# A conditioned residual stack with a LoRA MLP: B of the LoRA staged in two buffers, SILU and the x3 copy moved ahead on ScalarE, the third gate product ahead of the down product

## The chip, the cores and the metric

The program runs on one NeuronCore of a Trainium2 chip. The metric is the device time of one execution in microseconds; of several runs the median counts. The engines are TensorE (PE), VectorE (DVE), ScalarE (ACT) and GpSimd (POOL); SP only issues DMAs. Each runs its own instructions in order, and they meet through semaphores.

## The reference

All is float32. x is (128, 32, 512): 128 sequences of 32 rows. Four layers each add to x; the last is the one that matters here:

```python
x = x + L0(x)                       # causal long convolution (S4D), masked by length
x = x + einsum('bct,bcd->bdt', x, W1[cond]);  x = x + einsum('bct,bcd->bdt', x, W2[cond])
# L3: SwiGLU MLP with a LoRA pair per sequence; H = 512, F = 1376, rank 16, scale 0.5
gate = x @ W_gate.T + 0.5 * (x @ A_gate[i].T) @ B_gate[i].T
up   = x @ W_up.T   + 0.5 * (x @ A_up[i].T)   @ B_up[i].T
act  = silu(gate) * up
x = x + act @ W_down.T + 0.5 * (act @ A_down[i].T) @ B_down[i].T
```

`i` and `cond` are drawn per sequence, so the rows of A and B and the mixing weights are gathered by index.

## The kernel before, in words

**Split in two halves.** Each float32 operand of a matmul is split into a high part, a rounded copy that ACT writes (`*_high`), and a low part, the rest, which POOL or DVE subtracts (`*_low`). A product takes three passes: high by high, high by low, low by high.

**Stages.** The convolution comes first and ends near 165 us of the trace. Then the MLP runs over NT = 32 tiles of 128 rows (four sequences each). The two tiles of a block differ by p = 0 or 1, which picks buffers. Block 0 and block 15 are written out; the 14 blocks between run in a hardware loop on each engine, so a loop pass is two tiles, p = 0 and then p = 1. At the start of each block SP fetches the indices of the next DMAs into registers (line 188, `entries`); no other engine does.

**One tile.** The 1376 columns of gate and up are done in three parts q = 0, 1, 2 (352, 512 and 512 columns, `PAIRS`). `chunk(p, q, u)` is 12 matmuls of x3 by the gate (u = 0) or up (u = 1) weights into a PSUM bank; the banks of a part are picked by (p + q) % 2. `lora_b(t, p, q)` adds the LoRA product with B's rows, `bst`, and needs B's high part from ACT (`b_high`, line 582) and low part from POOL (`b_low`, line 459). ACT then takes SILU of the gate bank (`silu`, line 593), DVE multiplies by up (`act_mul`, 853), TensorE turns the result (`a_turn`, 1007), ACT and DVE split it (`a_high` 598, `a_low` 858), and `down(t, p, q)` multiplies it by the down weights (1018). The down accumulators are drained by `out_sum` (879, 880), which raises `evac`. The third part of a tile is turned and multiplied in the next one. In the second half of a tile TensorE mixes the next tile's x (`mix`, line 960), ACT copies it (`x3_copy`, 558), and TensorE turns it (`x3_turn`, 966).

**B.** `braw` holds the raw rows of B for one part; `bst` has two slots, picked by (p + q) % 2. SP loads part q (`load_b`, line 339) once `b_low` of the part before has read `braw`, so of three loads one stands in the tile ahead and two in the tile itself. ACT's `b_high` waits for the load; SILU of the part before is behind it in ACT's row.

**The rest of SP's row.** x and xb of the next tile (315, 316), the rows of A (322), of the down A, `ad` (329), the mixing weights (267), the store of the last tile (353) and the down B, bd (347). On POOL the tile begins with `x_sum` (440), x plus xb of the next tile; `b_low(t, 1)` comes behind it. All orders are written out by hand in `tile_io`, `tile_lows`, `tile_act`, `tile_dve` and `tile_pe`.

Of the kernel before, what the change touches and what calls it, by code (L numbers as in the profile page):

```python
# [19 lines left out]
P = 128  # L20
# [49 lines left out]
def cond_resid_kernel(nc, xT, x, lens, idx, ssm, dskip, cst, cstp, w1t, w2, wall, ta, tad, tb, tbd, out):  # L70
# [8 lines left out]
    with ctx:  # L79
# [15 lines left out]
        def split_buffers(name, shape):  # L95
# [45 lines left out]


        mask = sb("mask", [P, GB * RANK])
        braw = sb("braw", [P, 4 * 2 * P])
        bst = sb("bst", [P, 2, 4 * 2 * P], F32R)
        bdraw = sb("bdraw", [P, T])
        bdst = sb("bdst", [P, T], F32R)
# [16 lines left out]
            a1 da dch ph ex tg kuv kps uhi thi usp0 usp1 usp2 usp3 tsp0 tsp1 tsp2 tsp3 whi wlo wlv y0 y1 y2 y3  # L164
            ev0 ev1 ev2 ev3 yst0 yst1 done wz msk
            xin xsum x1hi x1lo wbd x3mm x3n x3t x3hi x3lo
            ag aghi aglo ad adhi adlo b bhi blo bd bdhi bdlo
            bfree la tm tmt thi2 tlo2 gu silu mul att ahi alo td tdm tdt tdhi tdlo accd evac ost""".split() + [
            f"wl{n}" for n in range(NW)]
        s = {n: sem("s_" + n) for n in names}  # L170
# [58 lines left out]
        def b_view(p, q):  # L229
            n = PAIRS[q][1] - PAIRS[q][0]  # L230
            return bst[:, (p + q) % 2, 0:n * 2 * P].rearrange("p (u j f) -> p j u f", u=2, f=P)

        def b_from(q):
            n = PAIRS[q][1] - PAIRS[q][0]
            return braw[:, 0:n * 2 * P].rearrange("p (j u f) -> p j u f", u=2, f=P)

        block = ctx.enter_context(nc.Block())

# [2 lines left out]
        def _(sp):  # L241
# [83 lines left out]
            def load_ad(t, e, first=False):  # L325
                if not first:
                    sp.wait_ge(s["adlo"], t)
                for b in range(GB):
                    sp.dma_start(adraw[:, b * WAD:(b + 1) * WAD], tad[e[b]].rearrange("a p w -> (a p) w")  # L329
                                 ).then_inc(s["ad"], 16)  # L330

            def load_b(t, e, q, first=False):
                if not first:
                    sp.wait_ge(s["blo"], t * 3 + q)
                    sp.sem_inc(s["bfree"], 1)
                o, w = PAIRS[q][0] * 2 * P, (PAIRS[q][1] - PAIRS[q][0]) * 2 * P
                for b in range(GB):
                    rows = tb[e[b], :, o:o + w].rearrange("a k w -> (a k) w")
                    sp.dma_start(braw[b * 2 * RANK:(b + 1) * 2 * RANK, 0:w],  # L339
                                 rows.unsqueeze(1).to_broadcast([RANK, 2, w])).then_inc(s["b"], 16)  # L340

            def load_bd(t, e, first=False):
                if not first:
                    sp.wait_ge(s["bdlo"], t)
                for b in range(GB):
                    rows = tbd[e[b]].rearrange("a k w -> (a k) w")
                    sp.dma_start(bdraw[b * 2 * RANK:(b + 1) * 2 * RANK, :],  # L347
                                 rows.unsqueeze(1).to_broadcast([RANK, 2, T])).then_inc(s["bd"], 16)
# [4 lines left out]
                sp.dma_start(out[bass.ds(row, TN), :], outb[:]).then_inc(s["ost"], 16)  # L353

            def tile_io(t, p, here, there, mixes, first=False, last=False):
                load_b(t, here, 1)
                if not last:
                    load_x(t + 1)
                    load_ag(t + 1, there)
                    load_ad(t + 1, there)  # L360
                    load_wbd(t if not first else None, mixes, 1 - p)
                load_b(t, here, 2)
                if not last:
                    load_b(t + 1, there, 0)
                if not first:
                    store_out(t - 1)
                if not last:
                    load_bd(t + 1, there)

            def block_io(i, first=False, last=False):  # L370
                here = entries(SP, i, 0, NA, 0, BB)
                there = None if last else entries(SP, i + 1, 0, NA, 0, GB)
                mixes = entries(SP, i, 1, NCOND, GB, BB)
                after = None if last else entries(SP, i + 1, 1, NCOND, 0, GB)
                if first:
                    load_x(0, True)
# [16 lines left out]
        def _(pool):  # L393
# [58 lines left out]
            def ad_low(t, p):  # L452
                pool.wait_ge(s["adhi"], t + 1)
                sub(ad_view(wd_lo, p), ad_from(), ad_view(wd_hi, p).bitcast(F32), ALU.subtract).then_inc(s["adlo"], 1)

            def b_low(t, p, q):
                pool.wait_ge(s["bhi"], t * 3 + q + 1)
                v = b_view(p, q)
                sub(v, b_from(q), v.bitcast(F32), ALU.subtract).then_inc(s["blo"], 1)  # L459

            def bd_low(t):
                pool.wait_ge(s["bdhi"], t + 1)
                sub(bdst[:], bdraw[:], bdst[:].bitcast(F32), ALU.subtract).then_inc(s["bdlo"], 1)
# [9 lines left out]
            def tile_lows(t, p, last=False):  # L473
                if not last:
                    x_sum(t + 1)
                b_low(t, p, 1)
                if not last:
                    ag_low(t + 1)
                    x1_low(t + 1)
                b_low(t, p, 2)  # L480
                if not last:
                    ad_low(t + 1, 1 - p)
                bd_low(t)
                if not last:
                    b_low(t + 1, 1 - p, 0)

            with pool.Fori(0, NBLK - 1) as i:
                tile_lows(i * 2, 0)
# [6 lines left out]
        def _(act):  # L495
# [56 lines left out]
            def x1_high(t):  # L552
                act.wait_ge(s["xsum"], t + 1)
                copy(x1_hi[:], xa[:], ACT.Copy).then_inc(s["x1hi"], 1)

            def x3_copy(t, p):
                act.wait_ge(s["x3mm"], t + 1)
                copy(x3n[:, p, :], misc, ACT.Copy).then_inc(s["x3n"], 1)
# [17 lines left out]
                copy(ad_view(wd_hi, p), ad_from(), ACT.Copy).then_inc(s["adhi"], 1)  # L576

            def b_high(t, p, q, free=None):
                act.wait_ge(s["b"], (t * 3 + q + 1) * 16 * GB)
                if free is not None:  # L580
                    act.wait_ge(s["gu"], free)
                copy(b_view(p, q), b_from(q), ACT.Copy, scale=odd[:, 0:1]).then_inc(s["bhi"], 1)  # L582

            def bd_high(t, first=False):
                act.wait_ge(s["bd"], (t + 1) * 16 * GB)
# [30 lines left out]
            def tile_act(t, p, first=False, last=False):  # L616
                if not first:
                    silu(t - 1, 1 - p, 2)
                    a_high(t - 1, 2)
                t_high(t)  # L620
                b_high(t, p, 1, None if first else t * 3)
                if not last:
                    ag_high(t + 1)
                    x1_high(t + 1)
                silu(t, p, 0)
                if not first:
                    td_high(t - 1)
                a_high(t, 0)
                b_high(t, p, 2, t * 3 + 1)
                if not last:  # L630
                    ad_high(t + 1, 1 - p, None if first else t)
                bd_high(t, first)
                silu(t, p, 1)
                a_high(t, 1)
                if not last:
                    b_high(t + 1, 1 - p, 0, t * 3 + 2)
                    x3_copy(t + 1, 1 - p)
                    x3_high(t + 1)

            tile_act(0, 0, first=True)  # L640
# [278 lines left out]
        def _(pe):  # L919
# [119 lines left out]
            def tile_pe(t, p, first=False, last=False):  # L1039
                pe.wait_ge(s["x3lo"], t + 1)  # L1040
                pe.wait_ge(s["aglo"], t + 1)
                chunk(p, 0, 0).then_inc(s["la"], 1)
                if not first:
                    a_turn(t - 1, 2)
                chunk(p, 0, 1)
                t_turn(t)
                if not first:
                    down(t - 1, 1 - p, 2)
                pe.wait_ge(s["tlo2"], t + 1)
                lora_b(t, p, 0)  # L1050
# [115 lines left out]
```

## Time and profile before

| | |
|---|---|
| median of 3 runs | 1201.24 us (1197.15 to 1202.5) |
| the profiled execution | 1201.6 us, span from first to last instruction 1199.8 us |
| TensorE | 1058.5 us busy (88% of the span), 6080 matmuls |
| ScalarE | 435.4 us (36%) |
| GpSimd | 532.0 us (44%) |
| VectorE | 315.3 us (26%) |
| granted TensorE clock, mean | 0.977 of full speed |
| the 32 MLP tiles | from 172.4 us to the end |

Busy time is averaged over the convolution and the MLP. A matmul's end is modelled and overlaps the next, so TensorE is read by the starts of its matmuls; a number in square brackets at the end of a row is the idle time ahead of it and who ended it.

### The profile page before, as it was taken

The page shows a single profiled execution, that of the slowest core. Times are in us where ns is not written, and L with a number is a line of the kernel's source. Part 1 is how long each engine was busy: PE and PEld are TensorE (multiplying, and loading weights), DVE is VectorE, ACT ScalarE, POOL GpSimd, SP SyncE. Part 2 cuts the span into 40 slices and gives each one's busy share as a digit, 9 for nine tenths or more (in the row PEclk, how much of TensorE's full clock was granted, in tenths as well). Part 3 has the DMA queues.
Part 4 walks back from the last instruction along what each step waited for, and adds up shares of the span by engine and source line. Part 5 has one row for each costly group of instructions (what it writes and reads, how often), then busy time and mean ns, then how long its engine had stood idle before and what let it go on. Part 6 is the DMA issues. An engine that isn't in the chain of part 4 may idle for free.

```text
span 1199.8 us, 19134 instructions
## 1 busy us (share of the span) xinstructions
PE 1058.5 (88%) x6080; PEld 929.2 (77%) x6080; DVE 315.3 (26%) x552; ACT 435.4 (36%) x660; POOL 532.0 (44%) x339
## 2 busy tenths in 40 slices
PE   0167837999999999999999999999999999999998
PEld 0166726878788888888787888788888888888886
DVE  8946501212122121222221222122212121212222
ACT  3434314333342433333333333333333243333331
POOL 4545454444353444343544444454435354435441
PEclk9979968999999999999999999999999999999999
DMA  8078723333233323332423233332323333323321
GB/s 315 9 266 285 261 78 98 105 97 106 84 105 103 107 87 112 96 106 85 117 66 117 83 107 103 101 109 82 118 84 107 103 105 92 116 89 106 104 68 36
DMA packets 100921, 135.52 MB, mean 113 GB/s; under 512 B 26339, under 2 KB 59364, under 8 KB 100900
## 3 DMA queue, kind: packets, MB, share of 16 engines
q1 hardware_dynamic: 99380, 133.35, 36.0%
q10 hardware_dynamic: 1520, 1.92, 0.5%
q8 instruction: 10, 0.16, 0.1%
q14 instruction: 11, 0.09, 0.0%
HBM read 118.21 MB, written 16.99 MB: 113 GB/s over the span
## 4 chain that ended last, share of the span: by engine, by line
SPq 30%; PE 27%; issue 12%; POOL 11%; DMA 10%; ACT 6%; DVE 3%; DVEq 0%; ACTq 0%; POOLq 0%
SPq L339 13%; PE ps L976 12%; POOL bst L459 8%; DMA braw<-in_tb 8%; PE ps L1018 7%; SPq L188 6%; ACT bst L582 5%; PE ps L945 4%; SPq L347 3%; SPq L267 3%; SPq L322 2%; SPq L329 2%; PE ps L1007 1%; POOL wg_lo L411 1%; PE ps L986 1%
## 5 line engine op out<-in xcount | busy, mean ns | idle before, releaser
L459 POOL TENSOR_TENSOR bst<-braw,bst 128x1024 fp32r<-128x1024 f32 (+1 forms) x96 | 212.2, 2210 | 242.4 <-ACT bst L582 242.4
L976 PE MATMUL ps<-wg_hi,x_hi 128*128 128x512 f32 (+2 forms) x768 | 299.0, 389 | 1.7 <-DVE x_lo L835 1.7
L976 PE MATMUL ps<-wg_lo,x_hi 128*128 128x512 f32 (+2 forms) x768 | 293.0, 382 | 0.0
L976 PE MATMUL ps<-wg_hi,x_lo 128*128 128x512 f32 (+2 forms) x768 | 293.0, 382 | 0.0
L440 POOL TENSOR_TENSOR x_raw<-x_raw,xb 128x512 f32<-128x512 f32 x32 | 41.2, 1287 | 329.3 <-DMA xb<-in_x 329.3
L582 ACT ACTIVATE bst<-braw,odd 128x1024 fp32r<-128x1024 f32 (+1 forms) x96 | 103.6, 1079 | 174.1 <-DMA braw<-in_tb 173.8
L976 PEld LDWEIGHTS ps<-wg_hi,x_lo 128*128 128x128 f32 x768 | 146.0, 190 | 26.0
L976 PEld LDWEIGHTS ps<-wg_hi,x_hi 128*128 128x128 f32 x768 | 146.6, 191 | 23.2 <-issue 2.0
L976 PEld LDWEIGHTS ps<-wg_lo,x_hi 128*128 128x128 f32 x768 | 146.4, 191 | 20.9
L1018 PE MATMUL ps<-wd_hi,at_hi 128*128 128x288 f32 (+1 forms) x704 | 158.9, 307 | 1.8 <-DVE at_lo L858 1.4
L598 ACT ACTIVATE at_hi<-ps 128x512 fp32r<-128x512 f32 (+1 forms) x96 | 53.9, 562 | 278.3 <-PE ps L1007 277.4
L1018 PE MATMUL ps<-wd_hi,at_lo 128*128 128x288 f32 (+1 forms) x704 | 150.7, 296 | 0.0
L1018 PE MATMUL ps<-wd_lo,at_hi 128*128 128x288 f32 (+1 forms) x704 | 149.9, 294 | 0.0
L1018 PEld LDWEIGHTS ps<-wd_hi,at_hi 128*128 128x128 f32 (+1 forms) x704 | 111.5, 189 | 15.2 <-DVE outb L880 13.4
L1018 PEld LDWEIGHTS ps<-wd_lo,at_hi 128*128 128x128 f32 (+1 forms) x704 | 112.9, 188 | 0.0
L1018 PEld LDWEIGHTS ps<-wd_hi,at_lo 128*128 128x128 f32 (+1 forms) x704 | 112.8, 188 | 0.0
L853 DVE TENSOR_TENSOR act_t<-act_t,ps 128x512 f32<-128x512 f32 (+1 forms) x96 | 60.4, 629 | 185.1 <-ACT act_t L593 185.1
L858 DVE TENSOR_TENSOR at_lo<-ps,at_hi 128x512 fp32r<-128x512 f32 (+1 forms) x96 | 62.2, 647 | 138.4 <-ACT at_hi L598 138.4
L1007 PE MATMUL ps<-cs,act_t 128*128 128x128 f32 (+1 forms) x352 | 56.0, 278 | 31.3 <-DVE act_t L853 31.1
L1007 PEld LDWEIGHTS ps<-cs,act_t 128*128 128x128 f32 (+1 forms) x352 | 41.5, 140 | 48.8 <-DVE act_t L853 41.3
L986 PE MATMUL ps<-bst,t_hi 128*128 128x512 f32 (+1 forms) x192 | 71.1, 371 | 0.9 <-DVE t_lo L847 0.9
L986 PE MATMUL ps<-bst,t_lo 128*128 128x512 f32 (+1 forms) x192 | 70.7, 368 | 0.0
(138 smaller groups left out, 1273.8 us busy)
## 6 DMA issues: line engine op xcount, KB each, us to landing
braw<-in_tb SPq DMA_DIRECT2D x256, 128.0 KB, 2.7
braw<-in_tb SPq DMA_DIRECT2D x128, 96.0 KB, 2.4
adraw<-in_tad SPq DMA_DIRECT2D x128, 88.0 KB, 2.1
ur<-in_xT SPq DMA_DIRECT2D x16, 512.0 KB, 4.4
x1p<-yo SPq DMA_DIRECT2D x16, 512.0 KB, 3.3
x_raw<-x1p SPq DMA_DIRECT2D x32, 256.0 KB, 2.8
xb<-in_x SPq DMA_DIRECT2D x32, 256.0 KB, 3.0
agraw<-in_ta SPq DMA_DIRECT2D x128, 64.0 KB, 2.4
```

What stands on the lines that cost most here:

```text
L188: _, values = nc.values_load_multi_w_load_instructions(row, engines=(engine,), min_val=0, max_val=count - 1)
L339: sp.dma_start(braw[b * 2 * RANK:(b + 1) * 2 * RANK, 0:w], rows.unsqueeze(1).to_broadcast([RANK, 2, w])).then_inc(s["b"], 16)
L459: sub(v, b_from(q), v.bitcast(F32), ALU.subtract).then_inc(s["blo"], 1)
L582: copy(b_view(p, q), b_from(q), ACT.Copy, scale=odd[:, 0:1]).then_inc(s["bhi"], 1)
L598: copy(ats[0][:, 0:n * P], atp[:, 0:n * P], ACT.Copy).then_inc(s["ahi"], 1)
L853: tt(act_t[:, 0:w], act_t[:, 0:w], gub[2 * ((p + q) % 2) + 1][:, 0:w], ALU.mult).then_inc(s["mul"], 1)
L858: tt(ats[1][:, 0:n * P], atp[:, 0:n * P], ats[0][:, 0:n * P].bitcast(F32), ALU.subtract).then_inc(s["alo"], 1)
L945: last = mm(yp[k][:, c * P:T], us[a][:, k, c * P:(c + 1) * P], ts_[b][:, k, 0:T - c * P], start=(c == 0 and a + b == 0), stop=(c == KT - 1 ...
L976: last = mm(bank[:, 0:n], x3s[a][:, k, :], wgs[b][:, k, o:o + n], start=(k == 0 and a + b == 0), stop=False, skip_group_check=True)
L986: last = mm(gub[2 * ((p + q) % 2) + u][:, 0:w], ts2[a][:, u, :], bst[:, (p + q) % 2, u * n:u * n + w], start=False, stop=(a == 1), skip_gr ...
L1007: last = nc.tensor.transpose(atp[0:m, o:o + P], act_t[:, o:o + m], ident)
L1018: last = mm(acc[h], ats[a][0:m, (j - j0) * P:(j - j0 + 1) * P], wds[b][0:m, j, o:o + DH], start=(q == 0 and j == j0 and a + b == 0), stop= ...
```

## The change

1. `braw` gets a second slot, picked by (p + q) % 2 like `bst`, and its loads two semaphores, `b0` and `b1`. A load waits for `b_low` of two parts earlier instead of one.
2. SP's row (`tile_io`): parts 0 and 1 of the next tile's B are loaded in the tile ahead, part 2 in the tile itself. The row is now x, A, B(t,2), mixing weights, store, B(t+1,0), `ad`, B(t+1,1), bd. Before it was B(t,1), x, A, `ad`, mixing weights, B(t,2), B(t+1,0), store, bd.
3. ACT's row (`tile_act`): `silu(t,0)`, `td_high` and `a_high(t,0)` come ahead of the A and x1 roundings, `silu(t,1)` ahead of `ad_high`, `a_high(t,1)` and `x3_copy` ahead of `b_high(t+1,0)`, and `bd_high` behind that.
4. POOL's row: `b_low(t+1,0)` ahead of `bd_low(t)`.
5. TensorE's row: `chunk(p,2,0)` ahead of the waits for `evac` and `adlo` and of `down(t,0)`.

```diff
-        braw = sb("braw", [P, 4 * 2 * P])
+        braw = sb("braw", [P, 2, 4 * 2 * P])
...
-            def load_b(t, e, q, first=False):
-                if not first:
-                    sp.wait_ge(s["blo"], t * 3 + q)
+            def load_b(t, e, p, q, free=None):
+                if free is not None:
+                    sp.wait_ge(s["blo"], free)
                     sp.sem_inc(s["bfree"], 1)
...
             def tile_io(t, p, here, there, mixes, first=False, last=False):
-                load_b(t, here, 1)
                 if not last:
                     load_x(t + 1)
                     load_ag(t + 1, there)
+                load_b(t, here, p, 2, t * 3 + 1)
+                if not last:
+                    load_wbd(t if not first else None, mixes, 1 - p)
+                if not first:
+                    store_out(t - 1)
+                if not last:
+                    load_b(t + 1, there, 1 - p, 0, t * 3 + 2)
                     load_ad(t + 1, there)
-                    load_wbd(t if not first else None, mixes, 1 - p)
-                load_b(t, here, 2)
-                if not last:
-                    load_b(t + 1, there, 0)
-                if not first:
-                    store_out(t - 1)
-                if not last:
+                    load_b(t + 1, there, 1 - p, 1, t * 3 + 3)
                     load_bd(t + 1, there)
...
-                    load_b(0, here[0:GB], 0, True)
+                    load_b(0, here[0:GB], 0, 0)
                     load_ad(0, here[0:GB], True)
+                    load_b(0, here[0:GB], 0, 1)
...
                 if not last:
                     ad_low(t + 1, 1 - p)
+                    b_low(t + 1, 1 - p, 0)
                 bd_low(t)
-                if not last:
-                    b_low(t + 1, 1 - p, 0)
...
-                act.wait_ge(s["b"], (t * 3 + q + 1) * 16 * GB)
+                act.wait_ge(s[f"b{slot}"], (t * 3 + q - slot) * 8 * GB + 16 * GB)
...
                 b_high(t, p, 1, None if first else t * 3)
+                silu(t, p, 0)
+                if not first:
+                    td_high(t - 1)
+                a_high(t, 0)
                 if not last:
                     ag_high(t + 1)
                     x1_high(t + 1)
-                silu(t, p, 0)
-                if not first:
-                    td_high(t - 1)
-                a_high(t, 0)
                 b_high(t, p, 2, t * 3 + 1)
...
                 lora_b(t, p, 1)
+                chunk(p, 2, 0)
                 if not first:
                     pe.wait_ge(s["evac"], t)
...
                 down(t, p, 0)
-                chunk(p, 2, 0)
                 a_turn(t, 1)
```

SP at the turn of a loop pass, before: behind the bd issues it fetches indices (line 188) and then issues B(t,1), `braw`.

```order
L347 DMA bdraw<-in_tbd 32x1x512
L385 UNCONDITIONAL_BRANCH
L385 ISA
L188 TENSOR_LOAD ixs
L188 ISA x17
L188 TENSOR_LOAD ixs
L188 ISA x9
L188 TENSOR_LOAD ixs
L188 ISA x9
L188 TENSOR_LOAD ixs
L188 ISA x8
L334 ISA
```

The same place after:

```order
L347 DMA bdraw<-in_tbd 32x1x512
L386 UNCONDITIONAL_BRANCH
L386 ISA
L188 TENSOR_LOAD ixs
L188 ISA x17
L188 TENSOR_LOAD ixs
L188 ISA x9
L188 TENSOR_LOAD ixs
L188 ISA x9
L188 TENSOR_LOAD ixs
L188 ISA x8
L315 ISA [waits s_x3mm]
```

The first thing behind the fetch was the load of B (line 334 is in `load_b`); now it is the load of x.

SP in the middle of a p = 0 tile of the loop, before, the store and what stands behind it:

```order
L353 ISA [waits s_evac]
L353 DMA out_x<-outb 128x512
L347 ISA [waits s_bdlo]
L347 DMA bdraw<-in_tbd 32x1x512
L347 ISA
```

After:

```order
L353 ISA [waits s_evac]
L353 DMA out_x<-outb 128x512
L334 REGISTER_ALU
L339 ISA [waits s_blo]
L339 DMA braw<-in_tb 32x1x768
L339 ISA
L339 DMA braw<-in_tb 32x1x768
L339 ISA
L339 DMA braw<-in_tb 32x1x768
L339 ISA
L339 DMA braw<-in_tb 32x1x768
L329 ISA [waits s_adlo]
```

Only bd stood behind the store; now B(t+1,0) and `ad` stand behind it too, then B(t+1,1) and bd.

ACT in the second half of the same tile, before, from `b_high(t,2)` to `x3_high` (`s_b` counts the loads of B, `s_ad` those of the down A, `s_gu` TensorE's `lora_b`):

```order
L582 ACTIVATE bst<-braw,odd 128x4x2x128 [waits s_gu,s_b]
L576 ACTIVATE wd_hi<-adraw 128x11x64 [waits s_td,s_ad]
L585 ISA
L588 ACTIVATE bdst<-bdraw,odd 128x512 [waits s_accd,s_bd]
L593 ACTIVATE act_t<-ps 128x512 [waits s_gu]
L598 ACTIVATE at_hi<-ps 128x512 [waits s_att]
L579 ISA
L582 ACTIVATE bst<-braw,odd 128x3x2x128 [waits s_gu,s_b]
L558 ACTIVATE x3n<-ps 128x512 [waits s_x3mm]
L562 ACTIVATE x_hi<-ps 128x512 [waits s_x3t]
```

After (lines from 579 on are one higher):

```order
L583 ACTIVATE bst<-braw,odd 128x4x2x128 [waits s_gu,s_b0]
L594 ACTIVATE act_t<-ps 128x512 [waits s_gu]
L576 ACTIVATE wd_hi<-adraw 128x11x64 [waits s_td,s_ad]
L599 ACTIVATE at_hi<-ps 128x512 [waits s_att]
L558 ACTIVATE x3n<-ps 128x512 [waits s_x3mm]
L580 ISA
L583 ACTIVATE bst<-braw,odd 128x3x2x128 [waits s_gu,s_b1]
L586 ISA
L589 ACTIVATE bdst<-bdraw,odd 128x512 [waits s_accd,s_bd]
L562 ACTIVATE x_hi<-ps 128x512 [waits s_x3t]
```

SILU moved ahead of `ad_high`, which still stands ahead of `a_high(t,1)`; the x3 copy moved ahead of B(t+1,0); `bd_high` moved behind it.

## Rows read from the trace of the kernel before

**Rows 1.** Waits, 241.34 to 1129.84: who for whom, us in total, times, longest.
```profile
ACT bst L582 <- DMA braw<-in_tb: 155.9, 65, 5.1
...
PE ps L1007 <- DVE act_t L853: 23.7, 22, 2.9
```

**Rows 2.** Timeline, TensorE: first matmuls of five tiles (start, us, engine, line, operation).
```profile
241.34 0.38 PE L976 MATMUL ps<-wg_hi,x_hi 128*128 128x480 f32 x1
...
657.29 0.38 PE L976 MATMUL ps<-wg_hi,x_hi 128*128 128x480 f32 x1
...
687.54 0.38 PE L976 MATMUL ps<-wg_hi,x_hi 128*128 128x480 f32 x1
...
720.33 0.38 PE L976 MATMUL ps<-wg_hi,x_hi 128*128 128x480 f32 x1
...
1129.84 0.38 PE L976 MATMUL ps<-wg_hi,x_hi 128*128 128x480 f32 x1
```

**Rows 3.** Timeline, TensorE: L986 and L1018, p = 1; two waits, p = 0.
```profile
672.75 0.40 PE L986 MATMUL ps<-bst,t_hi 128*128 128x512 f32 x1
...
673.85 0.53 PE L1018 MATMUL ps<-wd_hi,at_hi 128*128 128x288 f32 x2
...
700.83 0.55 PE L1007 MATMUL ps<-cs,act_t 128*128 128x128 f32 x3 [1.27 <-DVE act_t L853]
...
716.66 0.66 PE L966 MATMUL ps<-cs,x3n 128*128 128x128 f32 x4 [0.62 <-ACT x3n L558]
```

**Rows 4.** Timeline, ScalarE and TensorE, first tile.
```profile
185.26 1.15 ACT L582 ACTIVATE bst<-braw,odd 128x1024 fp32r<-128x1024 f32 x1 [4.80 <-DMA braw<-in_tb]
...
192.04 0.90 PE L1007 MATMUL ps<-cs,act_t 128*128 128x128 f32 x3 [7.42 <-DVE act_t L853]
```

**Rows 5.** Windows: length, busy per engine (instructions), granted clock, DMA share, GB/s.
```profile
256.25:261.00 4.75, 4.75 (x16) 3.80 (x17) 0.70 (x2) 0.49 (x1) 1.50 (x2) 0.64 0.38 113
...
192.00:197.00 5.00, 4.96 (x17) 4.06 (x18) 0.56 (x1) 0.73 (x2) 1.26 (x2) 0.67 0.37 107
```

**Rows 6.** Timeline, SP's DMA issues, around the turn of a loop pass.
```profile
678.78 0.43 SPq L353 DMA_DIRECT2D out_x<-outb  x1
679.40 2.85 SPq L347 DMA_DIRECT2D bdraw<-in_tbd  x4
690.08 2.85 SPq L339 DMA_DIRECT2D braw<-in_tb  x4
693.14 0.42 SPq L315 DMA_DIRECT2D x_raw<-x1p  x1
...
696.28 1.92 SPq L329 DMA_DIRECT2D adraw<-in_tad  x4
698.40 2.99 SPq L267 DMA_DIRECT2D wbd<-tm_d  x4
...
718.25 2.74 SPq L339 DMA_DIRECT2D braw<-in_tb  x4
```

**Rows 7.** The page's DMA issues: count, KB each, median us to landing.
```profile
adraw<-in_tad SPq DMA_DIRECT2D x128, 88.0 KB, 2.1
...
xb<-in_x SPq DMA_DIRECT2D x32, 256.0 KB, 3.0
```

**Rows 8.** Timeline, ScalarE: `ad_high`.
```profile
707.60 1.51 ACT L576 ACTIVATE wd_hi<-adraw 128x704 fp32r<-128x704 f32 x1
```

**Rows 9.** Timeline, GpSimd, the p = 0 tile of 687.54.
```profile
697.30 1.30 POOL L440 TENSOR_TENSOR x_raw<-x_raw,xb 128x512 f32<-128x512 f32 x1 [13.97 <-DMA xb<-in_x]
698.55 2.37 POOL L459 TENSOR_TENSOR bst<-braw,bst 128x1024 fp32r<-128x1024 f32 x1
...
710.13 2.08 POOL L454 TENSOR_TENSOR wd_lo<-adraw,wd_hi 128x704 fp32r<-128x704 f32 x1
712.16 1.30 POOL L463 TENSOR_TENSOR bdst<-bdraw,bdst 128x512 fp32r<-128x512 f32 x1
716.20 1.82 POOL L459 TENSOR_TENSOR bst<-braw,bst 128x768 fp32r<-128x768 f32 x1 [2.74 <-ACT bst L582]
```

More of the change, by code:

```diff
@@ L166, in cond_resid_kernel @@
             xin xsum x1hi x1lo wbd x3mm x3n x3t x3hi x3lo
-            ag aghi aglo ad adhi adlo b bhi blo bd bdhi bdlo
+            ag aghi aglo ad adhi adlo b0 b1 bhi blo bd bdhi bdlo
             bfree la tm tmt thi2 tlo2 gu silu mul att ahi alo td tdm tdt tdhi tdlo accd evac ost""".split() + [
@@ L231, in b_view, with b_from @@
             return bst[:, (p + q) % 2, 0:n * 2 * P].rearrange("p (u j f) -> p j u f", u=2, f=P)
-        def b_from(q):
+        def b_from(p, q):
             n = PAIRS[q][1] - PAIRS[q][0]
-            return braw[:, 0:n * 2 * P].rearrange("p (j u f) -> p j u f", u=2, f=P)
+            return braw[:, (p + q) % 2, 0:n * 2 * P].rearrange("p (j u f) -> p j u f", u=2, f=P)
         block = ctx.enter_context(nc.Block())
@@ L338, in load_b @@
                     rows = tb[e[b], :, o:o + w].rearrange("a k w -> (a k) w")
-                    sp.dma_start(braw[b * 2 * RANK:(b + 1) * 2 * RANK, 0:w],
-                                 rows.unsqueeze(1).to_broadcast([RANK, 2, w])).then_inc(s["b"], 16)
+                    sp.dma_start(braw[b * 2 * RANK:(b + 1) * 2 * RANK, (p + q) % 2, 0:w],
+                                 rows.unsqueeze(1).to_broadcast([RANK, 2, w])).then_inc(s[f"b{(p + q) % 2}"], 16)
             def load_bd(t, e, first=False):
@@ L359, in tile_io @@
                     load_ag(t + 1, there)
-                    load_ad(t + 1, there)
+                load_b(t, here, p, 2, t * 3 + 1)
+                if not last:
                     load_wbd(t if not first else None, mixes, 1 - p)
-                load_b(t, here, 2)
-                if not last:
-                    load_b(t + 1, there, 0)
                 if not first:
@@ L367, in tile_io @@
                 if not last:
+                    load_b(t + 1, there, 1 - p, 0, t * 3 + 2)
+                    load_ad(t + 1, there)
+                    load_b(t + 1, there, 1 - p, 1, t * 3 + 3)
                     load_bd(t + 1, there)
@@ L458, in b_low @@
                 v = b_view(p, q)
-                sub(v, b_from(q), v.bitcast(F32), ALU.subtract).then_inc(s["blo"], 1)
+                sub(v, b_from(p, q), v.bitcast(F32), ALU.subtract).then_inc(s["blo"], 1)
             def bd_low(t):
@@ L578, in b_high @@
             def b_high(t, p, q, free=None):
-                act.wait_ge(s["b"], (t * 3 + q + 1) * 16 * GB)
+                slot = (p + q) % 2
+                act.wait_ge(s[f"b{slot}"], (t * 3 + q - slot) * 8 * GB + 16 * GB)
                 if free is not None:
                     act.wait_ge(s["gu"], free)
-                copy(b_view(p, q), b_from(q), ACT.Copy, scale=odd[:, 0:1]).then_inc(s["bhi"], 1)
+                copy(b_view(p, q), b_from(p, q), ACT.Copy, scale=odd[:, 0:1]).then_inc(s["bhi"], 1)
             def bd_high(t, first=False):
@@ L621, in tile_act @@
                 b_high(t, p, 1, None if first else t * 3)
-                if not last:
-                    ag_high(t + 1)
-                    x1_high(t + 1)
                 silu(t, p, 0)
@@ L628, in tile_act @@
                 a_high(t, 0)
+                if not last:
+                    ag_high(t + 1)
+                    x1_high(t + 1)
                 b_high(t, p, 2, t * 3 + 1)
+                silu(t, p, 1)
                 if not last:
                     ad_high(t + 1, 1 - p, None if first else t)
-                bd_high(t, first)
-                silu(t, p, 1)
                 a_high(t, 1)
                 if not last:
+                    x3_copy(t + 1, 1 - p)
                     b_high(t + 1, 1 - p, 0, t * 3 + 2)
-                    x3_copy(t + 1, 1 - p)
+                bd_high(t, first)
+                if not last:
                     x3_high(t + 1)
```

## The prediction

> **What bounds the kernel now.** I read the waits first, then TensorE's own rows tile by tile, and then asked of each wait who was late. TensorE is the bound: between 241.34 and 1129.84, the 28 tiles that run in the loops, its recorded waits are short, and most of them stand before one instruction, the transpose of the activation, behind DVE's product [rows 1]. One loop pass takes two tiles. The tile with p = 1 takes 687.54 - 657.29 = 30.25 us, the one with p = 0 takes 720.33 - 687.54 = 32.79 us, and the 14 passes take 888.5 us, or 63.46 each [rows 2]. So a pass has some 3 us to give, all of it in the p = 0 tile: 1.27 before `a_turn(t,0)` and 0.62 before `x3_turn`, with smaller ones between [rows 3]. The reader should see whose they are: ACT stands 155.9 us, in 65 waits, before a `b_high` whose B rows have not landed [rows 1], and `silu` and `x3_copy` are queued behind it. The B load is late because SP, at the start of a pass, first fetches its indices: from the first bdraw issue to the next B issue is 690.08 - 679.40 = 10.7 us, of which the issues are 2.85 [rows 6]. That fetch is in the way once per pass. Only SP has it.
>
> **What the change removes.** In the p = 0 tile B(t,1) was loaded after the fetch; now it is loaded in the tile ahead, and `silu(t,0)`, `silu(t,1)` and `x3_copy` no longer stand behind a load of B. The waits before `a_turn(t,0)`, `a_turn(t,1)` and the old one before `x3_turn` go. That is up to 63.46 - 2 x 30.25 = 3.0 us per pass. The third gate product ahead of `down(t,0)` covers the wait for `out_sum`: from `lora_b(t,1)` to `down(t,0)` is 673.85 - 672.75 = 1.10, and four matmuls of 512 columns that start 0.23 apart take 0.92, so about 0.2 us per tile is wait [rows 3]. A tile with no wait at all is then 30.25 - 0.2 = 30.05.
>
> In the first tile the gain is larger. `silu(0,0)` stood behind `b_high(0,1)`, which waited 4.80 us for B and started at 185.26, and behind a wait for A; TensorE stood 7.42 us, and in the 5 us behind that its granted clock is 0.67, which loses (1 - 0.67) x 5 = 1.6 [rows 4, 5]. Now B(0,1) is issued before the tile begins, `silu(0,0)` follows its own product and ends under `chunk(p,1,0)`, and this is 7.4 + 1.6 = 9.0 us. The gain would be nothing if B(0,1) still came late, but its four issues now stand ahead of bd in SP's first row, with nothing to wait for.
>
> **What it moves, and this is where I chose.** Each SP issue is in order. Its row per tile is now x, A, B(t,2), the mixing weights, the store of the tile before, B(t+1,0), the down A (`ad`), B(t+1,1), bd. Two steps are moved back. `ad` was issued ahead of the store and now waits behind it; `bd_high` and `bd_low` come after B(t+1,0) instead of before it, so the bd issue, the last thing before the fetch, waits for a later instruction. And the first issue after the fetch is now x, on which `x_sum` waits at the head of POOL's tile, in front of `b_low(t,1)`. So a B that landed long ago is still rounded late. I follow that chain from the start of a p = 1 tile:
> `down(t,0)` waits for `out_sum` and starts at 673.85 - 657.29 = 16.56, so `out_sum` ends at 16.5 [rows 2, 3]. SP takes it up 0.2 later (as 718.02 to 718.25 after `b_low`), 16.7 [rows 6, 9]. Store 0.6, 17.3. B(t+1,0) 3.1 (690.08 to 693.14), 20.4 [rows 6]. `ad`: the fourth issue starts 1.6 after the first and lands 2.1 later, 24.1 [rows 6, 7]. `ad_high` 1.5, 25.6 [rows 8]. `ad_low` 2.1, 27.7; `b_low(t+1,0)` 1.8, 29.5; `bd_low` 1.3, 30.8 [rows 9]. SP 0.2, 31.0. bd issues and fetch 10.7, 41.7. x to xb 0.5, 42.2; landing 3.0, 45.2 [rows 6, 7]. `x_sum` 1.25, `b_low(t,1)` 2.4, 48.9 [rows 9].
> The p = 1 tile itself is 30.2: `ad_high` at 24.1 makes ACT late for `a_high` and `x3_copy` (24.1 + 1.5 + 0.5 + 0.6 = 26.7, where `x3_turn` is due at 26.4), 0.2 us. So in the p = 0 tile the low part of B is ready at 48.9 - 30.2 = 18.7, and `lora_b(t,1)` is due at 672.75 - 657.29 = 15.5 [rows 3]. TensorE waits 3.2 us at a place where it did not wait before. Behind it on TensorE stand `chunk(p,2,0)`, `down(t,0)` and all the rest; behind `x_sum` on POOL, the lows of A, x1 and B(t,2).
>
> The same tile's end: x is issued at 41.7 - 30.2 = 11.5, then x, xb and A take 3.1 (693.14 to 696.28), B(t,2) 3.1, the mixing weights 3.2, the store 0.6, B(t+1,0) 3.1, and `ad` lands 3.7 later, 28.3 [rows 6, 7]. `ad_high` stands ahead of `a_high(t,1)` and `x3_copy` on ACT: 1.5 + 0.5 + 0.6 more, 30.9 [rows 8]. From `x3_turn` to the next tile is 720.33 - 716.66 = 3.7 [rows 2, 3], so the p = 0 tile is 34.6. TensorE alone would have reached `x3_turn` 1.3 us earlier.
>
> **The clock.** The longest wait of before in a loop is 2.9 us [rows 1], and in the 4.75 us behind it the granted clock is 0.64, a mean of the two levels 1.2 and 2.4 GHz, which loses (1 - 0.64) x 4.75 = 1.7 us [rows 5]. My 3.2 us wait is longer still, so a drop is likely here too. But TensorE would wait 1.3 us for `x3_turn` anyway, and the loss falls into that: 33.25 + 1.7 = 34.95, some 0.3 above 34.6. I leave it out of the sum and keep it in the range. The Trainium skill (TensorE: Matmul & The Clock Gate, HAM oscillation) says that a kernel which waits for data in each pass can be put back to the low clock in every one of them. By that rule the cost would recur in each pass. The trace agrees as far as [rows 5] go, after the long wait the clock is down; it gives the last rival below.
>
> **The sum.** A pass is 30.2 + 34.6 = 64.8. Bounds: 64.4, if SP is handed over to at once, twice; and 65.6, if x lands as late as it did in the tile shown, x being issued at 693.14, xb some 0.5 later, and `x_sum` starting at 697.30, 3.65 where the median is 3.0, and the clock loss comes on top (33.25 + 0.65 + 1.7 = 35.6, less what of it `b_low` overlaps) [rows 5, 7, 9]. Fourteen passes: 907.2 against 888.5, +18.7. First tile -9.0. Ahead of the last block the fetch reads the indices of fewer loads, so x comes earlier there; of the 4.5 us that a p = 0 tile of the loop gets (34.6 - 30.1) I keep 0.7, an estimate, +0.7. The second and the last tile -0.2. Together +10.2 on the profiled run's 1201.6, which lies 0.4 above the median of 1201.24: about 1211.
>
> **The rivals.**
> The loads do what they are for, faster: if SP's chain reaches x 3.2 us sooner than I have it, every wait in the loop is gone, a pass is 60.1, 14 x 3.36 = 47, with the first tile 1145. For it speaks that SP's issues, added up with the durations of [rows 6], are only some 21 of 30 us a tile; against it, that the chain above is made of single instructions each of which waits for the one before. The decisive point is x issued before 8.3 us into the p = 0 tile. The Trainium skill (DMA: Bandwidth & Descriptors, Rules for kernel authors) advises to issue a DMA early and wait for it late so that its set-up is hidden; that rule gives this rival, and the trace agrees only where the queue before the DMA is free, which [rows 6] show it is not. I give 0.12 to it and to what lies near it.
> The new wait and the old ones nearly cancel: a chain 1 us shorter makes a pass of 63.8, +4.8 - 9.0 + 0.5, 1198. Break-even is a pass of 64.07, 0.7 below my sum, and some fifteen steps stand in the chain. 0.30.
> The new wait decides as worked out, a pass of 64.4 to 65.6, 1206 to 1223: 0.50.
> The clock loss is not hidden, because `ad` lands early while x lands late: 14 x 1.5 = 21 on top, 1232. Against it: both hang on the same SP queue. 0.08.
>
> A measurement of this kernel tells about 0.5%, 6 us, from no change. Slower by more than that: the last two cases, 0.58. Within: most of the middle case, 0.25. Faster: the rest of it and the first, 0.17. The range leaves out the clean gain and the unhidden clock: 1193 to 1224.
>
> **What would show it.** In the profile after, the p = 0 tile has a wait of about 3 us before L986 (`lora_b(t,1)`), released by POOL's `b_low`; POOL's `x_sum` starts near 15 us into that tile, against 9.8 before; ACT's wait before `wd_hi` (`ad_high`) appears, some 7 us a tile, and that before `b_high` is nearly gone; SP waits for `out_sum` and for `bd_low` instead of for `b_low`; the first tile is near 30 us. I am wrong if x is issued before 8 us into the p = 0 tile, if `ad` lands before 22 us into the p = 1 tile, or if TensorE waits before `a_turn(t,0)` again.

## The result, and the profile after

The changed kernel takes 1214.74 us (median of 4 runs, 1214.41 to 1220.0) against 1201.87 (4 runs): 1.0124 times as long, interval 1.010 to 1.0148. The profiled execution takes 1214.48 us, its span is 1212.6 against 1199.8, 12.8 us more.

The starts of the tiles on TensorE (start, us, engine, line, operation; L978 is L976 of before), the rows that answer to [rows 2]: the first two tiles, the first of the loop, three around one p = 0 tile of the loop, and the first behind it.

```profile
169.65 0.74 PE L978 MATMUL ps<-wg_hi,x_hi 128*128 128x480 f32 x1 [1.68 <-DVE x_lo L837]
...
198.56 0.38 PE L978 MATMUL ps<-wg_hi,x_hi 128*128 128x480 f32 x1
...
229.56 0.38 PE L978 MATMUL ps<-wg_hi,x_hi 128*128 128x480 f32 x1
...
656.53 0.38 PE L978 MATMUL ps<-wg_hi,x_hi 128*128 128x480 f32 x1
...
687.19 0.38 PE L978 MATMUL ps<-wg_hi,x_hi 128*128 128x480 f32 x1
...
721.61 0.38 PE L978 MATMUL ps<-wg_hi,x_hi 128*128 128x480 f32 x1
...
1141.87 0.38 PE L978 MATMUL ps<-wg_hi,x_hi 128*128 128x480 f32 x1
```

The account of the 12.8 us, by these rows and those of before:

| stretch | before | after | difference |
|---|---|---|---|
| up to the first tile | 172.40 | 169.65 | -2.7 |
| first tile | 38.81 | 28.91 | -9.9 |
| second tile | 30.13 | 31.00 | +0.9 |
| 14 loop passes | 888.5 | 912.3 | +23.8 |
| last block | 70.0 | 70.7 | +0.8 |

A loop pass takes 65.2 us where it took 63.5. The p = 1 tile shown takes 687.19 - 656.53 = 30.66, the p = 0 tile 721.61 - 687.19 = 34.42. (The first line is left out of the argument. Of the instructions up to SP's load of x for the first tile the change moves none, and that load is issued 2.9 us earlier already, at 157.61 instead of 160.50. The stretch ends between 169.65 and 171.79 us in the nine profiles of kernels whose `braw` has two slots, and at 172.40 and 174.99 in the two whose `braw` has one; whether that is chance is open.)

Now the waits from 229.56 to 1141.87 (us in total, times, longest), TensorE's, ACT's and SP's:

```profile
PE ps L988 <- POOL bst L460: 34.4, 14, 2.7
PE ps L968 <- ACT x3n L558: 11.2, 17, 1.8
...
ACT wd_hi L576 <- DMA adraw<-in_tad: 203.2, 28, 8.7
...
ACT bst L583 <- DMA braw<-in_tb: 25.1, 14, 2.1
...
SPq L347 <- POOL bdst L464: 151.5, 28, 6.3
SPq L353 <- DVE outb L882: 50.6, 14, 3.8
```

The wait of [rows 1] before the transposed activation is gone, and ACT's for B has shrunk from 155.9 to 25.1 us. Two others came in their place: 14 times, once per pass, TensorE waits for the low part of B, and ACT waits 203.2 us for `ad`.

The p = 0 tile of 687.19: TensorE, then SP, GpSimd and ACT. Times into the tile are start minus 687.19.

```profile
705.38 0.50 PE L988 MATMUL ps<-bst,t_hi 128*128 128x512 f32 x1 [2.59 <-POOL bst L460]
...
717.98 0.60 PE L968 MATMUL ps<-cs,x3n 128*128 128x128 f32 x4
```
```profile
687.88 2.80 SPq L347 DMA_DIRECT2D bdraw<-in_tbd  x4
698.36 0.33 SPq L315 DMA_DIRECT2D x_raw<-x1p  x1
698.79 0.38 SPq L316 DMA_DIRECT2D xb<-in_x  x1
...
707.87 0.41 SPq L353 DMA_DIRECT2D out_x<-outb  x1
708.64 2.92 SPq L339 DMA_DIRECT2D braw<-in_tb  x4
711.75 1.99 SPq L329 DMA_DIRECT2D adraw<-in_tad  x4
```
```profile
701.74 1.27 POOL L441 TENSOR_TENSOR x_raw<-x_raw,xb 128x512 f32<-128x512 f32 x1 [14.05 <-DMA xb<-in_x]
702.98 2.35 POOL L460 TENSOR_TENSOR bst<-braw,bst 128x1024 fp32r<-128x1024 f32 x1
```
```profile
715.35 1.49 ACT L576 ACTIVATE wd_hi<-adraw 128x704 fp32r<-128x704 f32 x1 [7.08 <-DMA adraw<-in_tad]
716.74 0.58 ACT L599 ACTIVATE at_hi<-ps 128x512 fp32r<-128x512 f32 x1
717.22 0.59 ACT L558 ACTIVATE x3n<-ps 128x512 f32<-128x512 f32 x1
```

To be seen: bd issued as the tile begins, the fetch behind it, x issued at 11.2 us, summed at 14.6 and the low part of B written from 15.8 to 18.1, where `lora_b(t,1)` is due at 15.4 (the matmuls ahead of it start at 14.96 and take 0.5). In the same tile ACT's copy of x3 ends at 717.81 and `x3_turn` starts at 717.98, without a wait. And the clock of three stretches of this tile (start and end, length, busy time and instructions of TensorE, its weight loads, VectorE, ScalarE and GpSimd, then granted clock, DMA share, GB/s):

```profile
687.19:703.00 15.81, 15.60 (x92) 13.92 (x90) 3.28 (x8) 3.25 (x6) 1.76 (x3) 1.00 0.22 67
...
706.00:710.00 4.00, 4.00 (x12) 3.15 (x11) 0.69 (x1) 1.63 (x2) 4.00 (x4) 0.57 0.23 74
710.00:721.61 11.61, 11.61 (x74) 10.52 (x73) 1.98 (x3) 4.88 (x7) 5.26 (x4) 1.00 0.40 110
```

Behind the 2.59 us wait the granted clock is 0.57 over 4 us, so most of them at the 1.2 GHz level: (1 - 0.57) x 4 = 1.7 us lost, an estimate. An earlier pass shows what this loss costs. In the p = 0 tile from 361.15 to 395.65 the wait is as long and the clock does not fall (the windows view again, and TensorE's two waits):

```profile
361.15:395.65 34.50, 30.45 (x177) 26.92 (x176) 6.63 (x13) 11.49 (x18) 14.02 (x10) 1.00 0.31 91
687.19:721.61 34.42, 31.83 (x178) 28.13 (x176) 6.62 (x13) 11.51 (x18) 14.02 (x10) 0.95 0.31 91
```
```profile
379.45 0.51 PE L988 MATMUL ps<-bst,t_hi 128*128 128x512 f32 x1 [2.70 <-POOL bst L460]
...
391.98 0.66 PE L968 MATMUL ps<-cs,x3n 128*128 128x128 f32 x4 [1.35 <-ACT x3n L558]
```

At full clock TensorE comes to `x3_turn` early and waits 1.35 us there; with the loss it does not wait. The tiles are 34.50 and 34.42 us long. The clock falls in the p = 0 tile of 11 of the 14 passes. Of the passes from the third on, the ten with the drop have p = 0 tiles of 34.50 us on average, the two without it 34.50 and 34.72.

### The profile page after: what moved, and what is told of

It reads as the page before. It is cut to its first block, busy times and chain, and to the rows that moved or that the text cites. A ratio compares the mean times of both kernels' runs of the same rounds, so it can differ in the third digit from the quotient of the medians.

```text
span 1212.6 us, 19132 instructions
## 1 busy us (share of the span) xinstructions
PE 1065.3 (88%) x6080; PEld 944.8 (78%) x6080; DVE 316.1 (26%) x552; ACT 428.5 (35%) x660; POOL 531.1 (44%) x339
## 4 chain that ended last, share of the span: by engine, by line
PE 41%; issue 27%; POOL 15%; SPq 9%; DVE 3%; ACT 3%; DMA 1%; POOLq 0%; DVEq 0%; ACTq 0%
PE ps L978 17%; PE ps L1020 11%; PE ps L947 6%; POOL bst L460 5%; PE ps L988 3%; POOL wd_lo L455 3%; SPq L188 2%; SPq L339 2%; POOL wg_lo L450 2%; POOL x_lo L445 2%; ACT wg_hi L569 2%; POOL bdst L464 2%; PE ps L1009 2%; POOL x_raw L441 1%; POOL wg_lo L412 1%
## 5 line engine op out<-in xcount | busy, mean ns | idle before, releaser
L978 PE MATMUL ps<-wg_hi,x_hi 128*128 128x512 f32 (+2 forms) x768 | 303.2, 395 | 1.7 <-DVE x_lo L837 1.7
L978 PE MATMUL ps<-wg_lo,x_hi 128*128 128x512 f32 (+2 forms) x768 | 296.9, 387 | 0.0
L978 PE MATMUL ps<-wg_hi,x_lo 128*128 128x512 f32 (+2 forms) x768 | 296.1, 386 | 0.0
L978 PEld LDWEIGHTS ps<-wg_hi,x_lo 128*128 128x128 f32 x768 | 148.2, 193 | 27.0
L978 PEld LDWEIGHTS ps<-wg_hi,x_hi 128*128 128x128 f32 x768 | 149.3, 194 | 25.5 <-issue 2.0
L978 PEld LDWEIGHTS ps<-wg_lo,x_hi 128*128 128x128 f32 x768 | 148.8, 194 | 23.1
L1020 PE MATMUL ps<-wd_hi,at_hi 128*128 128x288 f32 (+1 forms) x704 | 156.2, 304 | 1.4 <-DVE at_lo L860 1.4
L455 POOL TENSOR_TENSOR wd_lo<-adraw,wd_hi 128x704 fp32r<-128x704 f32 x32 | 66.6, 2081 | 196.3 <-ACT wd_hi L576 196.3
L576 ACT ACTIVATE wd_hi<-adraw 128x704 fp32r<-128x704 f32 x32 | 47.9, 1498 | 221.7 <-DMA adraw<-in_tad 221.7
L1020 PEld LDWEIGHTS ps<-wd_hi,at_hi 128*128 128x128 f32 (+1 forms) x704 | 114.3, 190 | 4.3 <-DVE at_lo L860 1.7
L988 PE MATMUL ps<-bst,t_hi 128*128 128x512 f32 (+1 forms) x192 | 74.5, 389 | 35.3 <-POOL bst L460 34.4
L594 ACT ACTIVATE act_t<-ps 128x512 f32<-128x512 f32 (+1 forms) x96 | 53.0, 552 | 94.1 <-PE ps L988 94.1
```

What stands on the lines that cost most here:

```text
L594: copy(act_t[:, 0:w], gub[2 * ((p + q) % 2)][:, 0:w], ACT.Silu).then_inc(s["silu"], 1)
L978: last = mm(bank[:, 0:n], x3s[a][:, k, :], wgs[b][:, k, o:o + n], start=(k == 0 and a + b == 0), stop=False, skip_group_check=True)
L988: last = mm(gub[2 * ((p + q) % 2) + u][:, 0:w], ts2[a][:, u, :], bst[:, (p + q) % 2, u * n:u * n + w], start=False, stop=(a == 1), skip_gr ...
L1020: last = mm(acc[h], ats[a][0:m, (j - j0) * P:(j - j0 + 1) * P], wds[b][0:m, j, o:o + DH], start=(q == 0 and j == j0 and a + b == 0), stop= ...
```

## The experiments

All ran beside the kernel before; its medians in these runs were 1199.99 to 1200.83 us. The ratios are to it.

### Taking away the wait before lora_b, in two ways

The claim that was boldest: the p = 0 tile is held at two ends by one SP queue, so that removing the wait one sees, the 2.6 us before `lora_b(t,1)`, brings nothing. First by GpSimd's order:

```diff
-                if not last:
-                    x_sum(t + 1)
                 b_low(t, p, 1)
+                if not last:
+                    x_sum(t + 1)
```

> The changed kernel, with GpSimd's x_sum behind b_low(t,1) instead of ahead of it, so that the low part of B no longer waits for x. Theory (two ends of one SP chain): the 2.6 us wait before lora_b(t,1) goes, but the p = 0 tile is held by ad, ad_high and the x3 copy as well, so TensorE waits some 4 us before x3_turn instead, a pass stays at 64.5 to 66 us and the time at 1208 to 1222. Rival (the wait for x is the whole cost): the 2.6 us and the clock loss behind it are given back in each pass, 14 x 4 us, 1155 to 1165.

Measured: 1238.15 us, 1.0323 times before (1.0293 to 1.0353). Then by SP's order, x ahead of the fetch:

```diff
             def block_io(i, first=False, last=False):
+                if not first:
+                    load_x(i * 2 + 1)
                 here = entries(SP, i, 0, NA, 0, BB)
...
-                    load_x(t + 1)
+                    if p or first:
+                        load_x(t + 1)
```

> The changed kernel, with the load of x for the p = 1 tile issued ahead of SP's index fetch instead of behind it. Theory: as with x_sum late, the wait before lora_b(t,1) goes and returns before x3_turn; the issues behind the fetch come 0.9 us sooner, so a pass gets up to 0.9 us shorter: 1200 to 1214. Rival (the fetch ahead of x is the whole cost): 1155 to 1165.

Measured: 1240.47 us, 1.0332 (1.0271 to 1.0394). Both rivals fall, but so do both of my numbers: the time did not stay, it rose by some 24 us. Nor do the 0.9 us show that I expected of the second: in its p = 0 tile from 700.80 x is issued 4.2 us into the tile, but the rows of A at 713.03, 12.2 into it, as in the changed kernel (699.37 - 687.19), since x takes up SP ahead of the fetch instead of behind it. TensorE's wait in the first of the two, in the p = 0 tile that starts at 699.55, the clock behind it, and the waits of 240 to 1160:

```profile
730.13 1.11 PE L968 MATMUL ps<-cs,x3n 128*128 128x128 f32 x4 [3.61 <-ACT x3n L558]
```
```profile
730.90:735.37 4.47, 4.47 (x26) 4.47 (x25) 1.28 (x2) 1.58 (x4) 3.35 (x3) 0.70 0.00 0
```
```profile
PE ps L968 <- ACT x3n L558: 58.5, 27, 4.0
PE ps L1009 <- DVE act_t L855: 2.3, 9, 0.4
```

The wait for B is gone and its time stands before `x3_turn`, as expected. What I had left out is the clock. In the changed kernel it falls behind `lora_b(t,1)`, where TensorE has slack: it would have waited for `x3_turn` in any case. Here it falls behind `x3_turn`, where nothing hides it, (1 - 0.70) x 4.47 = 1.3 us in this tile. That is one of the milder ones: this p = 0 tile takes 35.8 us, and in seven of the 14 passes the low clock lasts twice as long and the tile takes 36.5 to 37.3. In one pass the clock stays up behind a wait as long as the others, and there the tile is 34.28 us, as short as in the changed kernel:

```profile
930.00 0.66 PE L968 MATMUL ps<-cs,x3n 128*128 128x128 f32 x4 [3.76 <-ACT x3n L558]
```
```profile
899.40:933.68 34.28, 30.39 (x178) 26.84 (x176) 6.62 (x13) 11.52 (x18) 14.20 (x10) 1.00 0.31 92
```

The second kernel waits at the same place as long, in the tile from 700.80 for 3.67 us, and its granted clock over the loop is 0.96 too:

```profile
731.47 0.90 PE L971 MATMUL ps<-cs,x3n 128*128 128x128 f32 x3 [3.67 <-ACT x3n L561]
```

### Is it the clock?

To tell, the wait of the first kernel above was filled with work that nobody uses: 12 matmuls more per p = 0 tile, from the second block on.

```diff
                 lora_b(t, p, 2)
+                if p == 0 and not first:
+                    chunk(p, 1, 1)
```

> The changed kernel with x_sum behind b_low(t,1) (1238 us) and, ahead of x3_turn in each p = 0 tile of the loop and the last block, 12 matmuls more (a second chunk(p,1,1) into a bank that is free then; its result is overwritten and used by nothing). They take 2.8 us of the 3.8 us in which TensorE waits there. Theory (the 24 us between this and the changed kernel are the clock, which falls after that wait, with nothing behind it that hides the loss): the wait is only 1 us, the clock stays up, 1210 to 1220 although TensorE has more to do. Rival (the 24 us have another cause): 1236 to 1242, or more.

Measured: 1216.45 us, 1.0144 (1.0115 to 1.0172), 21.7 us less than without the additional matmuls. The wait before `x3_turn` is 0.91 and the stretch around it is at full clock:

```profile
717.94 0.66 PE L968 MATMUL ps<-cs,x3n 128*128 128x128 f32 x4 [0.91 <-ACT x3n L558]
```
```profile
712.00:721.62 9.62, 8.71 (x50) 7.43 (x49) 1.98 (x3) 4.88 (x7) 4.61 (x3) 1.00 0.37 107
```

Over all 14 passes the granted clock tells the same, 0.96 in the first kernel above and 1.00 here, where the loop is 25 us shorter with 167 more matmuls in the record:

```profile
230.33:1165.20 934.87, 873.33 (x4903) 777.28 (x4901) 185.37 (x364) 322.51 (x504) 397.38 (x253) 0.96 0.32 94
```
```profile
231.80:1141.55 909.75, 887.00 (x5070) 783.25 (x5069) 185.58 (x364) 323.71 (x504) 398.09 (x253) 1.00 0.33 97
```

So the clock is what the 24 us are in the first kernel: 21.7 of them came back with it. The second kernel was not filled; that it is the clock there too is read from its profile alone. And with the clock out of it the first claim holds: without the wait for B the time is that of the changed kernel, within 2 us.

### The two steps moved back on SP's queue

bd first: `bd_high` and `bd_low` ahead of the B of the next tile again, the x3 copy still ahead of both.

```diff
-                    b_low(t + 1, 1 - p, 0)
                 bd_low(t)
+                if not last:
+                    b_low(t + 1, 1 - p, 0)
...
                     x3_copy(t + 1, 1 - p)
-                    b_high(t + 1, 1 - p, 0, t * 3 + 2)
                 bd_high(t, first)
                 if not last:
+                    b_high(t + 1, 1 - p, 0, t * 3 + 2)
                     x3_high(t + 1)
```

> The changed kernel, with bd_high and bd_low back ahead of b_high(t+1,0) and b_low(t+1,0); the x3 copy stays ahead of both. Theory: bd_low no longer waits for b_low(t+1,0) (1.8 us), the fetch begins 1.8 us sooner and a pass is about 63.2 us: 1184 to 1196. Rival (only ad's place matters, bd's not): 1210 to 1218.

Measured: 1188.66 us, 0.9904 (0.988 to 0.9929): 26 us less than the changed kernel, 1.8 us for each of 14 passes, which is one `b_low` of 768 columns. Its waits from 232 to 1118, the clock of the loop, and x in the p = 0 tile from 613.00:

```profile
PE ps L969 <- ACT x3n L559: 25.4, 28, 1.8
PE ps L989 <- POOL bst L460: 12.1, 14, 1.3
```
```profile
232.04:1118.14 886.10, 848.60 (x4902) 752.68 (x4901) 185.33 (x364) 323.22 (x504) 396.65 (x253) 1.00 0.34 100
```
```profile
622.37 0.33 SPq L315 DMA_DIRECT2D x_raw<-x1p  x1
```

Both ends are still there and both come 1.7 to 1.8 us sooner: x is issued 9.4 us into the tile instead of 11.2, and the x3 copy ends 28.9 into it instead of 30.6. The wait for B is a third of what it was (12.1 us for 34.4). The recorded wait before `x3_turn` is larger, 25.4 us for 11.2, because the clock no longer falls ahead of it. The 26 us are still the chain and not the clock, for the changed kernel's tile at full clock takes 34.50 us and this one 32.61.

Then `ad`, issued behind A again instead of behind the store and B(t+1,0):

```diff
                     load_ag(t + 1, there)
+                    load_ad(t + 1, there)
                 load_b(t, here, p, 2, t * 3 + 1)
...
                     load_b(t + 1, there, 1 - p, 0, t * 3 + 2)
-                    load_ad(t + 1, there)
```

> The changed kernel, with ad loaded right behind the rows of A, ahead of B(t,2) and of the store, as in the kernel before. Theory: ad_high no longer waits, the x3 copy and the first B of the next tile come on time, bd is issued 3 us sooner and x 3 us sooner; both ends of the chain are gone, a pass is 60.1 to 61 us: 1143 to 1157. Rival (the wait for x behind the fetch stays whatever ad does): a pass of 63 to 64, 1185 to 1200.

Measured: 1142.41 us, 0.9525 (0.9493 to 0.9556), just below the 1143 to 1157 that I expected, the fastest kernel of the study and 72 us under the changed one. From the second tile of the loop on every tile of it takes 29.95 or 29.97 us (p = 1 and p = 0):

```profile
591.74 0.38 PE L978 MATMUL ps<-wg_hi,x_hi 128*128 128x480 f32 x1
...
621.71 0.38 PE L978 MATMUL ps<-wg_hi,x_hi 128*128 128x480 f32 x1
...
651.66 0.38 PE L978 MATMUL ps<-wg_hi,x_hi 128*128 128x480 f32 x1
```

From 240 to 1070 TensorE has one recorded wait. x is issued at 599.86, 8.1 us into the p = 0 tile of 591.74, ahead of the 8.3 that the prediction named for this case.

```profile
PE ps L988 <- POOL bst L460: 1.0, 1, 1.0
```
```profile
599.86 0.34 SPq L315 DMA_DIRECT2D x_raw<-x1p  x1
```

### ACT's and GpSimd's half of it

If `ad` stays late on SP, but ACT and GpSimd take it last:

```diff
-                    ad_low(t + 1, 1 - p)
                     b_low(t + 1, 1 - p, 0)
+                    ad_low(t + 1, 1 - p)
...
                 silu(t, p, 1)
-                if not last:
-                    ad_high(t + 1, 1 - p, None if first else t)
                 a_high(t, 1)
                 if not last:
                     x3_copy(t + 1, 1 - p)
                     b_high(t + 1, 1 - p, 0, t * 3 + 2)
+                    ad_high(t + 1, 1 - p, None if first else t)
```

> The changed kernel, SP's row untouched, with ad_high behind b_high(t+1,0) on ACT and ad_low behind b_low(t+1,0) on GpSimd. a_high(t,1) and the x3 copy no longer wait for ad. Theory: of the two ends the one before x3_turn goes; the other stays, since bd_low still comes last: ad lands at 24.1 us into the p = 1 tile, ad_high 25.6, ad_low 27.7, bd_low 29.0, x in the p = 0 tile at 9.7, low part of B ready at 17, a wait of 1.4 to 1.7 us before lora_b(t,1) and a pass of 61.5 to 62.2 us, 1162 to 1174. Rival (ACT's order is all there is to it, ad's place on SP costs nothing else): as with ad issued early, 1140 to 1147.

Measured: 1169.67 us, 0.9741 (0.9719 to 0.9762). The waits from 240 to 1100:

```profile
PE ps L987 <- POOL bst L460: 23.4, 14, 2.5
```

The end before `x3_turn` is gone; x is issued at 612.21, 10.1 us into the p = 0 tile of 602.06, and the other end is left with 1.5 to 1.7 us in most passes. So of the 72 us between the changed kernel and the one with `ad` early, 45 hang on ACT and GpSimd taking `ad` ahead of more urgent work; which of the two was not told apart. The other 27 need `ad` itself to be early. My reading of them, not tested by itself, is that as long as it lands late, `ad_low`, `bd_low`, bd and the fetch behind them are late too.

In two of the 14 passes the clock falls behind this wait, and no second chain hides it: those p = 0 tiles take 34.39 and 33.61 us, the others 31.7 to 31.95. Of the second of them:

```profile
681.16 0.50 PE L987 MATMUL ps<-bst,t_hi 128*128 128x512 f32 x1 [1.77 <-POOL bst L460]
```
```profile
681.00:688.00 7.00, 6.84 (x28) 5.76 (x29) 0.69 (x1) 1.63 (x2) 5.34 (x5) 0.76 0.33 103
```

### What the other parts bring

The buffers and the loads a tile ahead, with all other orders as before (SP's row with `ad` early):

> The kernel before with the two buffers and the loads of B a tile ahead, and nothing else of the change: ACT's, GpSimd's and TensorE's orders are those of before, SP's row is x, A, ad, B(t,2), mixing weights, store, B(t+1,0), B(t+1,1), bd. Theory: the buffers and ad's early place carry the gain; SP gets round in time, a pass is 60.5 to 61.2 us (the 0.2 us before down(t,0) are back in each tile), 1146 to 1156. Rival (SILU and the x3 copy must stand ahead of the LoRA roundings for the gain): a pass of 62 or more, above 1168.

Measured: 1150.94 us, 0.9599 (0.9578 to 0.962). Nearly all of its tiles take 30.22 or 30.23 us.

The changed orders of ACT and GpSimd, `ad` early, and TensorE's order of before:

```diff
                 lora_b(t, p, 1)
-                chunk(p, 2, 0)
...
                 down(t, p, 0)
+                chunk(p, 2, 0)
```

> The changed kernel with ad issued behind A, and the third gate product back behind down(t,0). Theory: every tile is bound by TensorE now, so the 0.2 us wait for out_sum shows in each of 31 tiles, +6 us on 1142: 1146 to 1150. Rival (hidden by something else): 1141 to 1144.

Measured: 1150.64 us, 0.9591 (0.9565 to 0.9618), a little above what I expected (8 us for the third gate product, not 6). The two differ in ACT's and GpSimd's orders alone and not in time. So with `ad` early the buffers and the loads bring some 50 of the 58 us and the third gate product the other 8; of ACT's and GpSimd's orders, bd's later place among them, nothing shows. Their single moves were not run apart.

And the third gate product alone, on the kernel before:

```diff
                 lora_b(t, p, 1)
+                chunk(p, 2, 0)
...
                 down(t, p, 0)
-                chunk(p, 2, 0)
```

> The kernel before with the third gate product ahead of down(t,0), and nothing else. Theory: its p = 0 tile is set by the chain of B loads, so at most the 0.2 us of the other tiles show, and in a loop held by that chain not even these: 1196 to 1201. Rival (the wait before down(t,0) is on the path everywhere): 6 us less, 1192 to 1195.

Measured: 1200.23 us, 0.9999 (0.9986 to 1.0012). From the third pass on its p = 1 tiles take 29.96 us, 0.3 less than before, and its p = 0 tiles 33.1 to 33.4, that much more. Its waits from 240 to 1130, the same two as before and both a little longer:

```profile
PE ps L1007 <- DVE act_t L853: 30.4, 27, 3.1
PE ps L966 <- ACT x3n L558: 8.1, 14, 0.7
```

## Why the prediction was right, point by point

**The sign and the size** came out: 1214.7 against 1211, inside 1193 to 1224, slower by 1.2%. The mechanism is the one forecast, and the runs show it: both ends of the chain, and each of the two steps moved back.

**What the change removes.** Right. The old waits are gone. The first tile gives 9.9 us where I had 9.0. The 0.2 us before `down(t,0)` are worth 8 us where every tile is bound by TensorE and nothing where a chain holds the loop; in the changed kernel the x3 copy sets the end of both tiles, so the free tile that I took (30.05; the p = 1 tile of the last kernel above has 29.96) does not decide its time.

**The chain.** I had x issued 11.5 us into the p = 0 tile, `x_sum` at 15.0 and the low part of B ready at 18.7; the rows show 11.2, 14.6 and 18.1. The wait before `lora_b(t,1)` is 2.6 recorded, for 3.2. In the p = 1 tile I had `ad_high` at 24.1; it starts 680.99 - 656.53 = 24.5 into the tile. The x3 copy of the p = 0 tile ends at 30.6, for 30.9, and the tile takes 34.4, for 34.6.

```profile
680.99 1.50 ACT L576 ACTIVATE wd_hi<-adraw 128x704 fp32r<-128x704 f32 x1 [7.29 <-DMA adraw<-in_tad]
```

**The clock.** The drop came, as supposed, and fell into the slack before `x3_turn`: the copy ends at 717.81 and TensorE gets there at 717.98. Two chains end within 0.2 us of each other. The tile of 361.15, where the clock stayed up, has the 1.3 us of slack that I had worked out for full clock, and is no shorter. The prediction gave 0.08 to an unhidden clock loss in the changed kernel. That I took the clock for a harmless term was right for the changed kernel and wrong in my expectation of the first two experiments, where the drop, at another place and in many passes twice as long, cost some 24 us.

**The sum.** The terms were less good than their total. The loop gave +23.8, I had +18.7: the p = 1 tile takes 30.5 rather than 30.2 (its wait before `x3_turn` is mostly 0.3 to 0.5). That is in part a slip: by my own figures `x3_turn` starts at 26.7 there and the next tile 3.7 later, which makes 30.4, or 2.8 us more over 14 passes. And the first pass takes 68 us, not 65, before the chain has settled; the p = 0 tiles, 34.4 on average, take a little of that back. The first tile gave 0.9 more than I counted, the second tile took 31.0 where I had 30.1, with a wait of 0.84 before `x3_turn`. That the total lies 3 us off and not 6 is luck: it owes 2.7 us to the stretch ahead of the first tile, for which the sum has no term.

**The rivals.** The clean gain, 1145, was real as a kernel: with `ad` early it is 1142. I gave as its decisive point x issued before 8.3 us; that kernel issues it at 8.1. The argument against it in the changed kernel, that each step of the chain waits for the one before, holds.

## What to carry to other kernels

A second buffer frees a load only if the queue in front of it is free: here one DMA, `ad`, moved behind a store and another load, turned a gain of 58 us into a loss of 13. When a DMA is moved on an in-order queue, follow everything behind it, and in particular the engines that take its data in order ahead of something urgent. And when a wait is removed and the time does not fall, ask what else ends there, before concluding that the wait did not count.

## What was not expected of the hardware

Twelve matmuls more per pass, whose result is thrown away, made a kernel 21.7 us faster (1216.45 against 1238.15). A wait of 3.6 us is followed by 4.5 us at a granted clock of 0.70; with the same place filled so that 0.9 us of wait is left, the clock stays at 1.00. The Trainium skill (TensorE: Matmul & The Clock Gate, HAM oscillation) describes a kernel whose TensorE waits for data in each pass and starts every pass at the low clock. These runs agree in most passes: the clock fell in the p = 0 tile of 13 of 14 in the kernel with the wait before `x3_turn`, and of 11 of 14 in the changed one. What they add is that the same loss can be free: behind the 2.6 us wait of the changed kernel 1.7 us are lost and the tile is no longer for it. And the length of the wait alone does not tell: after 1.77 us in one kernel and 2.59 in another the clock fell, after 2.70 and 3.76 in other passes it did not.
